# A windowed-attention layer and its feed-forward in one block, with the last head pair worked by token halves and each value projected once

### What is the reference?

```python
def _layer(x, wqkv, qs, ksc, wo, lg, lb, w1, b1, w2, b2):
    h = shift_token(x)                    # upper 64 features from the token before
    q, k, v = jnp.split(h @ wqkv, 3, axis=-1)
    ...                                   # 8 heads of 64
    q, k = l2norm(q) * qs, l2norm(k) * ksc
    q, k = rotary_xpos(q, k)
    o = local_attention(q, k, v)          # windows of 64 tokens, each sees its own and the one before
    x = x + o @ wo
    h = shift_token(x)
    h = (h - mu) / jnp.sqrt(var + 1e-05) * lg + lb
    a, g = jnp.split(h @ w1 + b1, 2, axis=-1)
    return x + (a * gelu(g)) @ w2 + b2

def _mlp(x, gw, uw, dw):                  # one expert; 64 of them and a shared one
    return silu(x @ gw.T) * (x @ uw.T) @ dw.T
```

### Which lines change?

- Values: four products of 128 tokens in place of eight of 128 overlapping ones. Each is copied from PSUM once (one copy by ScalarE and three by VectorE, where five and three were made), and seven DMAs, issued by SyncE, put the halves of a window into the slot of its neighbour. Keys are kept in two sets, of the even and the odd windows, with the order of own and previous keys swapped for even windows, and the mask with them.
- Softmax: a piece is half of the tokens for both heads of a pair. Row maxima and their biases are one instruction for a pair in place of two. The last pair's weighting with values, the output product, the residual and the shift go by token halves.
- Attention and feed-forward are one block. In the feed-forward the products down are put between those up, the high parts are shared by ScalarE and VectorE, and the last two units are plain f32 products.
- In both expert blocks the last two chunks are one plain f32 product each.
- The orders of all engines within a layer are new.

```diff
-VALUES_BY = {"act": [1, 0, 2, 4, 5], "dve": [3, 6, 7]}
-TURNED_BY = {"act": [(0, 0), (0, 1), (1, 1), (3, 1)], "dve": [(1, 0), (2, 0), (2, 1), (3, 0)]}
-HEADS_BY = {"act": [1, 2], "dve": [0, 3]}
+VALUES_BY = {"act": [2], "dve": [1, 0, 3]}
+TURNED_BY = {"act": [(0, 1), (1, 1), (3, 0)], "dve": [(0, 0), (1, 0), (2, 0), (2, 1), (3, 1)]}
+HEADS_BY = {"act": [1], "dve": [0, 2, 3, 4]}
+HIGHS_BY = {"act": [0, 2], "dve": [1, 3]}
...
+    HALVES, C = 2, len(HB)
+    units = [(s, c) for s in range(HALVES) for c in range(C)]
+    TAIL = len(units) - 2
+    W = T // HALVES
+    half = [slice(s * W, (s + 1) * W) for s in range(HALVES)]
...
+        def out_part(o):
+
+            return (o, slice(0, T)) if o < LAST else (LAST, half[o - LAST])
...
+            @block.sync
+            def _(sp):
+                if split is not None:
                     split.load_next(sp)
+                for j in range(NT):
+                    values_copied(sp, j)
+                    sp.dma_start(V[0:WIN, 2 * j, :], V[0:WIN, 2 * j + 1, :]).then_inc(vfill.sem, 16)
+                    if j + 1 < NT:
+                        sp.dma_start(V[WIN:P, 2 * j + 2, :], V[WIN:P, 2 * j + 1, :]).then_inc(vfill.sem, 16)
...
                 def down_product(j):
-                    s, first, final = j % RING, j == 0, j == CHUNKS - 1
-                    if final:
-                        pe.wait_ge(high.sem, high.at(j + 1))
-                    else:
-                        pe.wait_ge(low.sem, low.at(j + 1))
+                    s, first = j % RING, j == 0
+                    pe.wait_ge(low.sem, low.at(j + 1))
                     pe.matmul(ps[:, OUT, :], lhsT=wdh[:, s, :], rhs=hh[:, s, :], start=first, stop=False,
                               skip_group_check=True)
-                    if final:
-                        pe.wait_ge(wd_low.sem, wd_low.at(1))
                     pe.matmul(ps[:, OUT, :], lhsT=wdl[:, s, :], rhs=hh[:, s, :], start=False, stop=False,
                               skip_group_check=True)
-                    if final:
-                        pe.wait_ge(last_low.sem, last_low.at(1))
-                    pe.matmul(ps[:, OUT, :], lhsT=wdh[:, s, :], rhs=hl[:, s, :], start=False, stop=final,
+                    pe.matmul(ps[:, OUT, :], lhsT=wdh[:, s, :], rhs=hl[:, s, :], start=False, stop=False,
                               skip_group_check=True).then_inc(down.sem, 1)
+
+                def plain_down_product(j):
+                    pe.wait_ge(hidden.sem, hidden.at(j + 1))
+                    pe.matmul(ps[:, OUT, :], lhsT=raw[:, j, 2 * P:3 * P], rhs=h[:, j % HRING, :], start=False,
+                              stop=(j == CHUNKS - 1), skip_group_check=True).then_inc(down.sem, 1)
...
+                plain_down_product(CHUNKS - 2)
+                down_product(CHUNKS - LAG)
+                plain_down_product(CHUNKS - 1)
...
-                def values(w):
-
-                    if w == 0:
+                def values(j):
+
+                    if j == 0:
                         pe.wait_ge(shift_low.sem, shift_low.at(1))
                         pe.wait_ge(shift_low_b.sem, shift_low_b.at(1))
-                    before = [v for v in range(w) if VALUE[v] == VALUE[w]]
-                    if before:
-                        values_copied(pe, before[-1])
-                    c = slice(w * WIN, (w + 2) * WIN)
-                    three_passes(pe, ps[:, VALUE[w], :], (hTh[:, c], hTl[:, c]), both("wv"), True,
-                                 True).then_inc(vp.sem, 1)
+                    c = slice(WIN + j * P, WIN + (j + 1) * P)
+                    three_passes(pe, ps[:, j, :], (hTh[:, c], hTl[:, c]), both("wv"), True, True).then_inc(vp.sem, 1)
 
...
+                        own = slice(at, at + 6, 5) if w % 2 else slice(at, at + 5, 4)
                         for a in range(2):
-                            at = w // 2
-                            last = pe.matmul(ps[heads[w % 2], SCORE[p] + a, at * P:(at + 1) * P],
-                                             lhsT=qf[heads[a], p, w * WIN:(w + 1) * WIN],
-                                             rhs=kf[heads[a], p, w * WIN:(w + 2) * WIN], start=False, stop=True,
-                                             skip_group_check=True)
+                            keys = kf[heads[a], p, :].rearrange("p (b i) -> p b i", i=WIN)
+                            last = pe.matmul(ps[heads[w % 2], score_bank(p, a), at * P:(at + 1) * P],
+                                             lhsT=qf[heads[a], p, w * WIN:(w + 1) * WIN], rhs=keys[:, own, :],
+                                             start=False, stop=True, skip_group_check=True)
                     last.then_inc(sim.sem, 1)
...
+                def turn(p, s):
...
-                def weigh(p):
-
-                    for a in range(2):
-                        turned_copied(pe, p, a)
-                    if p:
-                        heads_copied(pe, p - 1)
-                    for w in range(NW):
+                def weigh(o):
+
+                    p = min(o, LAST)
+                    parts = range(2) if o < LAST else (o - LAST,)
+                    if o == 0:
+                        pe.wait_ge(vfill.sem, vfill.at(2 * NT - 1))
+                    for s in parts:
+                        turned_copied(pe, p, s)
+                    if 0 < o <= LAST:
+                        heads_copied(pe, o - 1)
+                    if o > LAST:
+                        turned_copied(pe, LAST, 0)
+                    for w in range(NW // 2 * parts[0], NW // 2 * (parts[-1] + 1)):
                         for a in range(2):
-                            last = pe.matmul(ps[heads[a], OUT, w * WIN:(w + 1) * WIN],
+                            slot = w // 2 * 2 + a
+                            last = pe.matmul(ps[heads[a], OUT[o], w * WIN:(w + 1) * WIN],
                                              lhsT=V[:, w, (2 * p + a) * DH:(2 * p + a + 1) * DH],
-                                             rhs=PT[:, NW // 2 * a + w // 2, heads[w % 2]], start=True, stop=True)
+                                             rhs=PT[:, slot, heads[w % 2]], start=True, stop=True)
                     last.then_inc(pv.sem, 1)
 
-                def out_product(p):
-
-
-                    if p == 0:
+                def out_product(p, s):
+
+
...
+                    last = pe.matmul(ps[:, SUM[s], 0:W], lhsT=wo[:, p * P:(p + 1) * P], rhs=oT[:, p, half[s]],
+                                     start=(p == 0), stop=(p == LAST))
...
+                def plain_down(u):
+
+                    s, c = units[u]
+                    m, out = HB[c], ps[:, NORMED[s], W:2 * W]
+                    pe.wait_ge(hid.sem, hid.at(u + 1))
+                    last = pe.matmul(out, lhsT=w2_tail[0:m, (c - 1) * P:c * P], rhs=hm[0:m, u, :], start=False,
+                                     stop=(c == C - 1))
+                    if c == C - 1:
+                        last.then_inc(dn.sem, 1)
...
+                weigh(3)
                 turn(3, 1)
-                out_product(1)
-                weigh(3)
-                out_product(2)
-                out_product(3)
-                keep_busy(pr, pe, TURN, 3)
+                out_product(3, 0)
+                out_product(2, 1)
+                weigh(4)
+                center(0)
+                out_product(3, 1)
+                keep_busy(pr, pe, PROJ, 2)
+                variance(0)
+                center(1)
+                keep_busy(pr, pe, PROJ, 3)
+                variance(1)
+                keep_busy(pr, pe, PROJ, 2)
+                up_product(0)
+                up_product(1)
+                up_product(2)
+                up_product(3)
+                down_high(0)
+                up_product(4)
+                down_high(1)
+                down_low(0)
+                up_product(5)
+                down_high(3)
+                down_high(2)
+                down_low(1)
+                plain_down(4)
+                down_low(3)
+                down_low(2)
+                plain_down(5)
+                keep_busy(pr, pe, PROJ, 4)
 
             @block.scalar
...
-                def row_max(p, a):
...
-                    dve.tensor_reduce(mx[:, w], ps[:, SCORE[p] + a, :].rearrange("p (w k) -> p w k", k=P),
-                                      AX_X, ALU.max).then_inc(maxed.sem, 1)
...
+                    at = score_bank(p, 0)
+                    dve.tensor_reduce(mx[:, :], ps[:, at:at + 2, :].rearrange("p a (w k) -> p (a w) k", k=P), AX_X,
+                                      ALU.max).then_inc(maxed.sem, 1)
...
+                residual(0)
+                shift_lower(0)
+                copy_o(4)
+                residual(1)
+                shift_lower(1)
+                next_low(2)
...
```

More of the change, by code:

```diff
@@ L272, in moe_phase @@
         hidden = pr.step("hidden", CHUNKS)
[L273 to L277, removed]
+        high = pr.step("hidden_high", CHUNKS - PLAIN)
+        low = pr.step("hidden_low", CHUNKS - PLAIN)
```

(123 more changed lines are left out.)

584 lines of the change are left out of this document (255 added, 329 removed).

### What does the profiler show before the change?

How to read it: one execution, slowest core, us unless ns; L and a number is a source line. 1 busy time by engine, 2 the same in 40 slices (tenths; PEclk the granted TensorE clock), 3 DMA queues, 4 the chain that set the end, 5 groups by cost and what they waited for, 6 DMA issues and landing times. The chain is left out here.

```text
span 655.8 us, 10367 instructions; the slowest of 8 cores (653.4 to 655.8 us)
## 1 busy us (share of the span) xinstructions
PE 610.1 (93%) x3328; PEld 390.1 (59%) x3328; DVE 518.1 (79%) x852; ACT 442.3 (67%) x1063; POOL 381.7 (58%) x351
## 2 busy tenths in 40 slices
PE   8899999899899989889999989989999889999997
PEld 4667778433333333466777856756776557766765
DVE  2899897789977999499988877968795548955875
ACT  5658777687627764475888846974795647954865
POOL 1779999369923997067999956424532024314413
PEclk9999999999999999999999999999999999999999
DMA  8940000100000000200000031100000000000000
GB/s 214 305 159 1 0 1 0 45 0 0 1 0 0 1 0 0 107 9 1 0 1 0 1 124 58 63 2 1 1 1 1 22 0 1 2 1 0 2 1 17
DMA packets 4165, 18.86 MB, mean 29 GB/s; under 512 B 1040, under 2 KB 1552, under 8 KB 2704
## 3 DMA queue, kind: packets, MB, share of 16 engines
q1 hardware_dynamic: 3968, 18.14, 8.8%
q10 hardware_dynamic: 144, 0.07, 0.0%
HBM read 17.94 MB, written 0.26 MB: 28 GB/s over the span
## 5 line engine op out<-in xcount | busy, mean ns | idle before, releaser
L670 POOL TENSOR_TENSOR hlm<-hm,hhm 128x512 fp32r<-128x512 f32 x90 | 123.4, 1374 | 9.3 <-ACT hhm L578 8.5
L467 PE MATMUL banks<-xhm,wghm 128*128 128x512 f32 x184 | 75.1, 408 | 6.7 <-DVE gum L317 3.5
L567 ACT ACTIVATE sgm<-banks 128x512 f32<-128x512 f32 x92 | 54.9, 597 | 38.6 <-PE banks L471 38.2
L1166 POOL TENSOR_TENSOR dBu_mamba<-dtu_mamba,Bs_mamba 128x1024 f32<-128x1024 f32 x30 | 70.2, 2358 | 6.6 <-ACT Bs_mamba L1003 3.3
L471 PE MATMUL banks<-xlm,wghm 128*128 128x512 f32 x184 | 73.6, 400 | 0.0
L468 PE MATMUL banks<-xhm,wglm 128*128 128x512 f32 x184 | 73.3, 399 | 0.0
L1210 DVE TENSOR_TENSOR_SCAN hs_mamba<-banks,dBu_mamba 128x1024 f32<-128x1024 f32 x32 | 72.2, 2278 | 0.2
L317 DVE TENSOR_TENSOR gum<-banks,sgm 128x512 f32<-128x512 f32 x88 | 60.2, 686 | 15.0 <-ACT sgm L567 14.2
L578 ACT ACTIVATE hhm<-hm 128x512 fp32r<-128x512 f32 x92 | 57.7, 627 | 13.8 <-DVE hm L325 13.5
L325 DVE TENSOR_TENSOR hm<-banks,gum 128x512 f32<-128x512 f32 x88 | 59.3, 681 | 6.8 <-POOL hlm L670 4.9
L908 PE MATMUL banks<-ffn_raw,ident 128*128 128x512 f32 x128 | 62.9, 617 | 1.0 <-DVE ffn_raw L1224 1.0
(11 more groups left out here) (270 smaller groups left out, 1495.0 us busy)
## 6 DMA issues: line engine op xcount, KB each, us to landing
expert_raw<-in_experts SPq DMA_DIRECT2D x7, 1152.0 KB, 14.5
ffn_raw<-in_ffn SPq DMA_DIRECT2D x2, 1813.0 KB, 8.5
rot<-in_consts SPq DMA_DIRECT2D x2, 1024.0 KB, 8.1
mamba_w<-in_mamba SPq DMA_DIRECT2D x2, 696.0 KB, 14.3
ffn_vec<-in_ffn SPq DMA_DIRECT2D x2, 262.5 KB, 23.0
expert_raw<-in_experts SPq DMA_DIRECT2D x2, 192.0 KB, 3.9
expert_raw<-in_experts SPq DMA_DIRECT2D x1, 384.0 KB, 5.5
cell_w<-in_cell SPq DMA_DIRECT2D x1, 321.5 KB, 3.0
```

The source lines that it names most:

```text
L467: pe.matmul(ps[:, bank, :], lhsT=wgh[:, s, at:at + P], rhs=xh[:, :], start=True, stop=False)
L567: act.activation(sg[:, q % 2, :], ps[:, 2 + q % 2, :], ACT.Silu).then_inc(silu.sem, 1)
L670: pool.tensor_tensor(hl[:, j % RING, :], h[:, j % HRING, :], hh[:, j % RING, :].bitcast(F32), ALU.subtract).then_inc(low.sem, 1)
L1166: pool.tensor_tensor(dBu[:, slot, :, :], dtu[:, :, :], Bs[:, slot, :].unsqueeze(1).to_broadcast([P, HALF, T]), ALU.mult).then_inc(driven.s ...
```

### What were the times without the change?

| | us |
|---|---|
| time, median of 3 (lowest to highest) | 658.09 (657.74 to 658.27) |
| the profiled execution | 657.54 |
| its span on the slowest core | 655.8 |
| PE busy (share of the span) | 610.1 (93%) |
| DVE busy | 518.1 (79%) |
| ACT busy | 442.3 (67%) |
| POOL busy | 381.7 (58%) |

### What did the forecast say?

Bound: TensorE (93% busy) behind a chain in the layers, one serial chain at each layer's end. 4 x (1.9 + 2.1 + 0.6) = 18.4 plus 2 x 1.3 = 2.6 gives 21 us: 658.1 to 637, range 629 to 646.

### Faster or slower?

New time over old: 0.9842, so faster.

The kernel takes 647.43 us (median of 4, 647.25 to 647.92), against 657.91 us (657.42 to 658.27) of the kernel before in the same session: ratio 0.9842, 95% interval 0.983 to 0.9854. It is 10.5 us faster, where 21 were forecast, and outside the stated range of 629 to 646. In some executions of these programs the cores of one die show a lower granted clock and the time is 12 us or more longer; they are left out of every time here.

What follows compares the result with a forecast made beforehand.

Steps and rivals of the forecast that it cites:

- one gain for all four layers: Whole layers: the saving of 1.9 + 2.1 + 0.6 us counted alike in each of four, 18.4 us.
- the values' 1.9 us a layer: Value products: 12 of 24 passes go, 2.8 us of TensorE a layer; 1.9 counted, since some passes filled waits.
- The attention's end, 2.1 us a layer: Weighting, copy, output product and residual by halves take 1.75 us off the path, the block's border 0.3; together 2.1.
- the feed-forward's end, 0.6: Each feed-forward's end: plain f32 products in place of split passes, at half the expert blocks' width, give 0.6 us.
- The expert ends, 1.3 us each: Ends of two expert blocks: a plain f32 product starts at once, without high and low parts; 1.3 us each.
- The danger named: Middle of every layer: TensorE waits for seven DMA copies and both heads' maxima, 6 us a layer; 661 us, chance 0.03.

### Why was the prediction wrong about the size?

The direction was right and the size was not: 21 us were forecast, 10.5 came. By terms, from marks in the traces: the saved value passes were to give 7.6 us in four layers and gave some 0.3, so 7.3 are missing; the first layer's middle lost 4.4 us that the other three did not lose; the two expert ends gave 1.4 in place of 2.6; and the attention's end with the feed-forward gave 13.1 in place of 10.8. 21 - 7.3 - 4.4 - 1.2 + 2.3 = 10.4.

**The main causes of what was measured.** The feed-forward's stretch, from the second half's residual to the layer's end, went from 13.3 to 10.8 us in each of the four layers, 10 us in all. The trace puts all of it ahead of the first product behind the norm: that product starts 2.5 us behind the second residual, where it started 5.1 us behind the one residual, as the first half's residual comes 2.3 us before the second half's and no block's border stands between. This is read from the traces; no run put the halves back. The two expert ends gave 0.7 us each and the attention of three layers 0.7 to 0.9 us each. Against that stands the first layer, whose attention became 3.65 us slower.

**A step that failed: one gain for all four layers, 4.4 us.** The prediction multiplied one layer's gain by four. The first layer also splits the next layer's weights into high and low parts, and the new orders moved ScalarE's first high part, and with it GpSimd's first low part, from behind the last exponentials into the middle. There GpSimd's 2.13 us subtraction of 906 columns held VectorE's normalisation for 2.49 us in place of 0.69, on all eight cores, and TensorE idled 2.51 us. With GpSimd's subtractions left out the first layer's attention took 46.9 us in place of 50.95, and the kernel 644.2 us. That is the cause shown for this layer. It has three parts. The stall: with nine idle products in TensorE's gap, and so the clock held, the last normalisation started at 43.25 us in place of the 41.65 it has without the subtractions, so 1.6 us. The clock: on the core looked at, 2.35 us more without these products, with the granted clock at 0.50 (the lower level, 1.2 GHz) from 424 to 428 us, and 1.00 with them; 1.2 to 1.4 us on other cores. And on three of the eight cores 1.25 us at the layer's start, where another subtraction, also moved ahead, holds the scaling of the rotation tables for up to 3.3 us in place of 1.7. The move was readable in the diff: the forecast gave the moved instructions on GpSimd and ScalarE no price at all.

The Trainium skill says in SBUF — State Buffer, section Who interferes with whom, that a VectorE instruction with two SBUF inputs contends with a GpSimd instruction that reads SBUF, not with one that only writes it, and that issue order decides who blocks. The trace agrees: started 0.19 us behind the subtraction the normalisation took 2.49 us, beside a GpSimd memset of the same 906 columns (0.85 us) 0.69.

**The step that failed most: the values' 1.9 us a layer, 7.3 us.** The last normalisation starts 40.84 us into the last layer, where it started at 40.97. The forecast counted 2.8 us of passes and took 70% of it. As a price of a pass that was sound: with every value product made twice, 12 passes more, each of the last three layers took 1.8 us more (1.35 of it ahead of the first maximum, where the change had saved nothing; the three passes behind it cost 0.5). What it missed is what else the new order changed. The third pair's maximum starts at 29.71 us in place of 30.85, so 1.1 us had been gained; then it takes 1.23 us, since it serves both heads, where the first head's took 0.69, and its bias 0.96 in place of 0.49, since GpSimd's key multiplication holds it. The exponentials of that pair start where they started before (the bias ends at 31.93 and 32.06 us), and from there ScalarE is busy 8.47 of 8.70 us (before, 8.60 of 8.80). The last layer before (opened at 592.41) and after (opened at 585.59):

```profile
623.26 0.69 DVE L1963 TENSOR_REDUCE mxf<-banks 128x4 f32<-128x512 f32 x1
623.98 0.49 DVE L1973 SCALAR_TENSOR_TENSOR nbf<-mxf,cqf 128x4 f32<-128x4 f32 x1
...
633.38 0.69 DVE L1989 TENSOR_TENSOR Prf<-Prf,rsmf 128x512 f32<-128x512 f32 x1
```

```profile
615.30 1.23 DVE L2187 TENSOR_REDUCE mxf<-banks 128x8 f32<-128x1024 f32 x1 [0.43 <-PE banks L1719]
616.56 0.96 DVE L2196 SCALAR_TENSOR_TENSOR nbf<-mxf,cqf 128x8 f32<-128x8 f32 x1
...
626.43 0.69 DVE L2213 TENSOR_TENSOR Prf<-Prf,rsmf 128x512 f32<-128x512 f32 x1
```

Taking the row maximum over every second key gave 0.5 us a layer, holding GpSimd's key multiplication back until the bias was made gave 0.4, though the third pair's bias then ended 1.3 and 0.8 us sooner (at 30.66 and 31.16 us). So this is a part and not the whole; in the first of these runs ScalarE then idled 0.64 us for transposed pieces before the pair's second half.

The first three maxima stand 7.5 us apart in all of these: with the maximum halved 7.51, with a bias of 0.17 us 7.54, and 1.8 us more of VectorE's copies cost nothing. The trace shows a ring that none of these edits touches. Behind a pair's scores TensorE runs the six passes of the next projection; ScalarE squares their result, and this square stands ahead of the eight exponentials in ScalarE's order; the next pair's scores wait for the last exponential. In the last layer after:

```profile
609.33 0.60 ACT L1915 ACTIVATE sq_f<-banks 128x512 f32<-128x512 f32 x1 [1.39 <-PE banks L1670]
609.82 0.46 ACT L1946 ACTIVATE Prf<-banks,nbf,cqf 128x128 f32<-128x128 f32 x1
...
612.87 0.50 ACT L1946 ACTIVATE Prf<-banks,nbf,cqf 128x128 f32<-128x128 f32 x1
...
613.61 0.59 PE L1712 MATMUL banks<-mask,ident_b 128*128 128x512 bf16 x2
```

The first two pairs' exponentials start as the square ends, at 16.70 and 24.23 us into the layer, also in the runs with the shorter maximum and the shorter bias (16.71 to 16.73 and 24.20 to 24.26). In the kernel before, the first pair's square stood between the exponentials of its two heads. That this ring sets the 7.5 us is read from the traces and not shown by a run: in the second round TensorE's own passes end at the same time as the exponentials, and neither ScalarE's order nor TensorE's between two pairs' scores was changed in a run.

**The attention's end, 2.1 us a layer: too small; the feed-forward's end, 0.6: nothing.** From the last normalisation's start to the second residual's end it went from 5.99 to 5.21 us, and from there to the first product behind the norm by 2.6 us: 3.4 together. Halving the serial steps was the right mechanism. The stretch behind that product, where the plain products and the shared high parts were to give 0.6 us, takes 8.2 us in both kernels.

**The expert ends, 1.3 us each: 0.7.** The forecast had the last hidden values' high and low part (0.76 and 0.83 us) on the path. In the trace before they are not what ends last: VectorE's low part ends at 383.42 and its pass starts at 383.77, at the end of six passes that had begun at 382.51, behind GpSimd's low part of the chunk before. And the forecast let the plain product start as soon as its hidden values were there. TensorE was never free in that stretch: the values were ready at 381.28 us and the product started at 381.92. From 380.37 to there it ran the other plain product and three passes; at 0.23 us a pass that leaves about 0.86 us for the plain one, an estimate, where the three passes that it replaces take 0.69.

**The danger named did not come.** Slower by waits in the middle of every layer was to follow from waiting for the copies and for both heads' maxima. Weighting did not wait for the seven copies by DMA: in the first layer the last of them was issued at 407.98 us and the first weighting began at 419.41, straight behind the scores. The maximum for both heads took back what is told above, and no layer but the first became slower.

### What carries over to other kernels?

When a stage repeats, price each of its runs with the side work that only that run carries; here one run of four gave back 3.65 us. Before moving work on an engine off the critical path, list the instructions of its neighbour that it will now overlap: here a 2.1 us GpSimd subtraction held a VectorE normalisation on the chain, which ended 0.55 us behind it. What the instruction reads counts: in the kernel before, a VectorE product with one input in PSUM ran beside such a subtraction in its usual 0.69 us (403.20 us, the subtraction from 402.63 for 2.13). Passes saved on one engine may buy nothing where a ring through another engine is as long, as the trace suggests here: follow the order in which a pair's work returns to the same banks before pricing them. A gap on TensorE costs more than its length if the clock falls behind it; where a gap can't be closed, idle products held the clock here.

### What did the runs show that was not expected?

- A VectorE instruction of 8 columns took 0.17 us alone and 0.41, 0.74, 0.96 and 1.27 us beside GpSimd's 1.28 us multiplication, ending with it within 0.02 us in the case shown. Its cost there is the rest of the other engine's instruction.
- A TensorE gap of 2.51 us was followed by a granted clock of 0.50 over the next four microseconds; by the Trainium skill (TensorE: Matmul & The Clock Gate, What's actually happening) activity is what releases the throttle. The trace agrees: with nine products in the gap the clock was 1.00 on all eight cores. But the fall did not come every time: with the value products or their copies made twice, three of sixteen cores had a gap of 2.45 to 2.52 us at this place and kept the upper level.
- Edits that gained 0.4 to 0.5 us in an undisturbed layer moved the whole kernel by 4.0 and 4.6 us, since they shifted the first layer's instructions against each other. By the time of the whole kernel alone, two explanations of the layers' middle would have passed that the layers' own times refute.
